# Last graph's attention: half of the units turned over by TensorE in fp32, a quarter with low halves by GpSimd

## The chip, the cores and the metric

One core of a Trainium2 chip runs the whole kernel. The metric is the device time of one execution in microseconds, of which 1977.3 us are the profiled span. TensorE is called PE (PEld its weight loads), VectorE DVE, ScalarE ACT, GpSimd POOL, SyncE SP. The DMAs are issued by SP.

## The reference, cut to what matters

There are 16 graphs of 512 nodes with 384 features. Each goes through two layers of a gated graph network (exponentials of products, masked by the adjacency matrix, then a normalisation and a residual), and after them through one attention with 12 heads of 32 features:

```python
def _L1_gnn_ref(input_graph, adj, Wq, bq, Wk, bk, Wv, bv, beta):
    q = _split_heads(input_graph @ Wq + bq)
    k = _split_heads(input_graph @ Wk + bk)
    v = _split_heads(input_graph @ Wv + bv)
    scores = einsum('bhqd,bhkd->bhqk', q, k) / sqrt(HD)
    scores = scores + beta * adj_e
    scores = where(adj_e > 0, scores, -9e15)
    probs = softmax(scores, axis=-1)
    out = einsum('bhqk,bhkd->bhqd', probs, v)
...
x = _layernorm(x + _L0_gnn_ref(x, adj, ...))
x = _layernorm(x + _L1_gnn_ref(x, adj, ...))
```

The change is in the attention, between the scores and the product with v.

## The kernel before, in words

Most numbers are carried as pairs of fp16: a high half (the number rounded to fp16) and a low half (what is left). The work of the attention is cut into units. A unit is one head and one block of 128 query nodes, so a graph has 48 units, numbered through from 0 to 767 over all graphs. Four units in a row (four heads of one block) fill one bank of head outputs.

One unit goes through these steps. `qk` (L813) is one product on PE, 128x512 scores into one of four PSUM banks (`scores`, SCORES = 4). `masked_scores` (L1140) on VectorE adds the bias and takes the row's maximum. `exp_scores` (L949) on ScalarE writes the exponentials over the scores in the same bank. `p_high` (L958) on ScalarE makes the high half in SBUF (`p_split`), `p_low` (L1146) on VectorE the low half from the bank and the high half. `turn_over` (L643) on SyncE issues one DMA transpose of both halves into `pT`. `pv` (L827, L829) on PE makes eight products of it with v. After four units `sums_of_heads` (L964, ScalarE), `invert` (L1154, VectorE) and `merge` (L1307 to L1316, GpSimd) divide by the sums and add to the rows; a finished row block is normalised (L1160 to L1167, L1320, L1322) and stored (L616). A bank of scores comes free for `qk` of unit s + 4 when `p_low` of unit s is done.

The graphs are staged. In turn n (from -1 to 16) the attention of graph n - 1 runs beside the second layer of graph n and the first of graph n + 1. The turns 1 to 14 have all three and are called turn, number 15 has no first layer (drain), and number 16 has attention alone (last). In the second layer GpSimd multiplies and adds the normalised rows (L1288, L1290), and PE transposes blocks of them in fp32 through the identity matrix (L769).

The order on each engine is written out by hand, as strings: letters for streams of steps, numbers for how many of the stream come next. Each engine works in exactly this order and waits on semaphores. K is the stream of the split, turned and multiplied units (on PE `pv`, on SyncE `turn_over`), F that of the scores, maxima and exponentials, P the bias blocks, M the merges, N the last normalisation, G on PE everything of the layers and projections (on SyncE it is a load of the stacked q and k).

## Time and profile before

| what | us |
|---|---|
| median of three executions | 1978.09 |
| lowest and highest | 1976.64, 1979.24 |
| the profiled execution | 1979.05 |
| its span | 1977.3 |
| PE busy | 1885.1 (95%) |
| DVE busy | 1732.0 (88%) |
| ACT busy | 1633.5 (83%) |
| POOL busy | 1281.6 (65%) |
| mean granted PE clock | 0.969 |

Busy times are the time an engine had an instruction under way. The granted clock is a share of PE's full 2.4 GHz; 0.5 is its lower level, 1.2 GHz. A busy share over the whole span is a mean over stages with different limits, so it does not say by itself which engine sets the time.

### The profile page before, as it was taken

The page shows a single profiled execution, that of the slowest core. Times are in us where ns is not written, and L with a number is a line of the kernel's source. Part 1 is how long each engine was busy: PE and PEld are TensorE (multiplying, and loading weights), DVE is VectorE, ACT ScalarE, POOL GpSimd, SP SyncE. Part 2 cuts the span into 40 slices and gives each one's busy share as a digit, 9 for nine tenths or more (in the row PEclk, how much of TensorE's full clock was granted, in tenths as well). Part 3 has the DMA queues.
Part 4 walks back from the last instruction along what each step waited for, and adds up shares of the span by engine and source line. Part 5 has one row for each costly group of instructions (what it writes and reads, how often), then busy time and mean ns, then how long its engine had stood idle before and what let it go on. Part 6 is the DMA issues. An engine that isn't in the chain of part 4 may idle for free.

```text
span 1977.3 us, 49891 instructions
## 1 busy us (share of the span) xinstructions
PE 1885.1 (95%) x17516; PEld 1268.2 (64%) x17516; DVE 1732.0 (88%) x4175; ACT 1633.5 (83%) x3034; POOL 1281.6 (65%) x1691
## 2 busy tenths in 40 slices
PE   8999999999999999999999999999999999999754
PEld 4566666766666676666667666666766666676532
DVE  4457989898998989899898989989898998989877
ACT  4447898888989888898988889898898989889875
POOL 4274676767667676766767676675766667576533
PEclk9899999999999999999999999999999999999765
DMA  6216999999999999999999999999998999999999
GB/s 197 65 32 136 187 197 191 198 180 187 203 195 193 192 187 192 186 202 191 196 191 191 187 190 195 201 186 192 185 199 183 201 194 194 191 182 186 200 196 172
DMA packets 942874, 361.95 MB, mean 183 GB/s; under 512 B 823968, under 2 KB 917920, under 8 KB 942624
## 3 DMA queue, kind: packets, MB, share of 16 engines
q1 hardware_dynamic: 942624, 358.77, 91.1%
q8 instruction: 139, 2.28, 0.5%
q14 instruction: 111, 0.91, 0.2%
HBM read 119.54 MB, written 37.75 MB: 80 GB/s over the span
## 4 chain that ended last, share of the span: by engine, by line
PE 63%; DVE 11%; POOL 9%; ACT 9%; issue 6%; DMA 2%; DVEq 0%; POOLq 0%; SPq 0%; ACTq 0%
PE work L683 37%; PE scores L813 6%; PE work L754 5%; PE work L756 4%; PE work L755 4%; PE heads_out L827 3%; DVE scores L1140 3%; POOL nat L1288 2%; POOL nat L1290 2%; DVE p_split L1146 2%; ACT scores L949 2%; DMA pT<-p_split 2%; PE heads_out L829 2%; ACT nat L909 1%; ACT p_split L958 1%
## 5 line engine op out<-in xcount | busy, mean ns | idle before, releaser
L949 ACT ACTIVATE scores<-scores,neg_max 128x512 f32<-128x512 f32 x768 | 508.1, 667 | 74.9 <-DVE neg_max L1140 69.4
L1140 DVE CUSTOM_DVE_ANT_0 scores<-scores,bias 128x512 f32<-128x512 f32 x768 | 526.5, 695 | 39.0 <-PE scores L813 34.2
L1146 DVE SCALAR_TENSOR_TENSOR p_split<-scores,p_split 128x512 f16<-128x512 f32 x768 | 519.5, 681 | 45.1 <-ACT p_split L958 43.8
L958 ACT ACTIVATE p_split<-scores 128x512 f16<-128x512 f32 x768 | 458.5, 604 | 12.3 <-DMA pT<-p_split 3.4
L813 PE MATMUL scores<-k_stack,q_stack 96*128 96x512 f16 x768 | 280.7, 394 | 32.0 <-DVE p_split L1146 28.8
L827 PE MATMUL heads_out<-v_sb,pT 128*128 128x66 f16 x3072 | 249.1, 193 | 26.5 <-DMA pT<-p_split 16.3
L827 PEld LDWEIGHTS heads_out<-v_sb,pT 128*128 128x128 f16 x3072 | 216.1, 98 | 64.2 <-DMA pT<-p_split 17.0
L829 PE MATMUL heads_out<-v_sb,pT 128*128 128x34 f16 x3072 | 240.6, 181 | 0.0
L829 PEld LDWEIGHTS heads_out<-v_sb,pT 128*128 128x128 f16 x3072 | 199.0, 97 | 50.1 <-issue 5.3
L1279 POOL TENSOR_TENSOR erow<-erow,adjT_sb 128x512 f32<-128x512 f32 x128 | 170.8, 1335 | 51.5 <-ACT erow L890 51.4
L754 PE MATMUL work<-hl_hi,e_hi 128*128 128x386 f32 x512 | 196.6, 384 | 4.1 <-POOL e_lo L1269 3.6
L1310 POOL TENSOR_TENSOR heads<-heads,inv_sum 128x128 f32<-128x128 f32 x192 | 81.6, 425 | 169.4 <-DVE inv_sum L1154 160.7
L1269 POOL TENSOR_TENSOR e_lo<-erow,e_hi 128x512 fp32r<-128x512 f32 x96 | 122.8, 1279 | 90.3 <-ACT e_hi L895 90.2
L756 PE MATMUL work<-hl_hi,e_lo 128*128 128x386 f32 x512 | 173.4, 339 | 0.0
L755 PE MATMUL work<-hl_lo,e_hi 128*128 128x384 f32 x512 | 172.9, 338 | 0.0
L873 ACT CAST hw_hi<-work 128x512 f16<-128x512 f32 x192 | 114.1, 596 | 50.8 <-PE work L683 50.8
L1023 DVE TENSOR_TENSOR hw_lo<-work,hw_hi 128x512 f16<-128x512 f32 x192 | 129.8, 682 | 24.8 <-ACT hw_hi L873 24.8
L1274 POOL TENSOR_TENSOR hl_lo<-lin_rows,hl_hi 128x384 fp32r<-128x384 f32 x128 | 118.8, 933 | 30.3 <-ACT hl_hi L885 30.2
L683 PE MATMUL work<-hw_hi,xa_hi 128*128 128x128 f16 (+3 forms) x528 | 126.4, 264 | 5.0 <-DVE work L1049 2.8
L1258 POOL TENSOR_SCALAR masked<-bias 128x512 f32<-128x512 f32 x64 | 123.3, 1927 | 9.5 <-DMA bias<-in_adj 3.0
L683 PE MATMUL work<-hw_lo,xa_hi 128*128 128x128 f16 (+3 forms) x528 | 128.8, 264 | 0.0
L683 PE MATMUL work<-hw_hi,xa_lo 128*128 128x128 f16 (+3 forms) x528 | 128.1, 264 | 0.0
(131 smaller groups left out, 5670.6 us busy)
## 6 DMA issues: line engine op xcount, KB each, us to landing
qk_dram<-qk_split SPq DMA_DIRECT2D x96, 256.0 KB, 3.1
q_stack<-qk_dram SPq DMA_DIRECT2D x144, 128.0 KB, 3.0
k_stack<-qk_dram SPq DMA_DIRECT2D x144, 128.0 KB, 3.1
adjT_sb<-in_adjT SPq DMA_DIRECT2D x64, 256.0 KB, 3.1
bias<-in_adj SPq DMA_DIRECT2D x64, 256.0 KB, 3.3
xT_stage<-in_xT SPq DMA_DIRECT2D x48, 256.0 KB, 3.2
rows<-in_x SPq DMA_DIRECT2D x16, 768.0 KB, 5.1
pT<-p_split SPq DMA_TRANSPOSE x768, 3.5
```

The lines of the kernel that those rows point to most:

```text
L683: last = nc.tensor.matmul(dst, a(k), b(k), start=(k == 0 and j == 0), stop=(k == KB - 1 and j == 2))
L754: nc.tensor.matmul(work[b][:, 0:FEAT + 2], e_hi[:, j, cols], hl_hi[:, j, :], start=(j == 0), stop=False)
L755: nc.tensor.matmul(work[b][:, 0:FEAT], e_hi[:, j, cols], hl_lo[:, j, :], start=False, stop=False)
L756: last = nc.tensor.matmul(work[b][:, 0:FEAT + 2], e_lo[:, j, cols], hl_hi[:, j, :], start=False, stop=(j == NB - 1))
L813: nc.tensor.matmul(scores[s % SCORES][:, :], q_stack[0:3 * HD, slot, i * P:(i + 1) * P], k_stack[0:3 * HD, slot, :], start=True, stop=True ...
L827: nc.tensor.matmul(heads_out[:, cols], pT[:, s % TURNED, j, :], v_sb[:, j, h, :], start=(j == 0), stop=False)
L829: last = nc.tensor.matmul(heads_out[:, high], pT[:, s % TURNED, NB + j, :], v_sb[:, j, h, HD:], start=False, stop=(j == NB - 1))
L949: nc.scalar.activation(scores[s % SCORES][:, :], scores[s % SCORES][:, :], ACT.Exp, bias=neg_max[:, s % UNITS:s % UNITS + 1], scale=-1.0). ...
L958: nc.scalar.mul(p_split[:, s % SPLITS, 0, :], scores[s % SCORES][:, :], P_SCALE).then_inc(p_hi_done, 1)
L1140: nc.vector.tensor_tensor_reduce(out=scores[s % SCORES][:, :], in0=scores[s % SCORES][:, :], in1=bias[:, i, :], scale=-1.0 / SCORE_SCALE, ...
L1146: nc.vector.scalar_tensor_tensor(out=p_split[:, s % SPLITS, 1, :], in0=scores[s % SCORES][:, :], scalar=P_SCALE, in1=p_split[:, s % SPLITS ...
L1279: nc.gpsimd.tensor_mul(erow[:, r % E_ROWS, :], erow[:, r % E_ROWS, :], adjT_sb[:, j, :]).then_inc(e_done, 1)
```

## The change

In the last graph (units from LAST = 720 on) the exponentials go to one of four SBUF buffers (`p_whole`, in the place of `adjT_sb`). Of each four units, number 0 and 2 are flipped: PE transposes the exponentials in fp32 into a bank of the layers' work (`flip`), VectorE or ScalarE, by turns, copies them to SBUF (`flat`), and PE multiplies them with v in whole fp32 (`v_whole`, made by GpSimd in the place of `nat`). They have no halves and no DMA transpose. Number 3 is pooled: its exponential comes already scaled, since the logarithm of the scale is added to its maximum (`max_raised`), and GpSimd subtracts the high half. Number 1 goes as before, but from SBUF. In the last but one graph number 3 of each four is pooled too, with its exponential in `xT_stage`. In the last graph a bank of scores comes free when the exponential is taken. The orders of all engines are written anew, in all turns.

```diff
+FLAT = 4
+FLIPPED, POOLED, POOLED_BEFORE = (0, 2), (3,), (3,)
...
+LAST = UNITS * (GRAPHS - 1)
+
+
+def flipped(s):
+
+    return s >= LAST and s % GROUP in FLIPPED
+
+
+def pooled(s):
+
+    return s >= LAST and s % GROUP in POOLED or LAST - UNITS <= s < LAST and s % GROUP in POOLED_BEFORE
+
+
+HALVED = [s for s in range(UNITS * GRAPHS) if not flipped(s)]
+LANE = {s: lane for lane, s in enumerate(HALVED)}
+FLIPS = [s for s in range(UNITS * GRAPHS) if flipped(s)]
+FLAT_VECTOR, FLAT_SCALAR = FLIPS[::2], FLIPS[1::2]
+LOW_BY_VECTOR = {s: at for at, s in enumerate(s for s in HALVED if not pooled(s))}
+LOW_BY_GPSIMD = {s: at for at, s in enumerate(s for s in HALVED if pooled(s))}
...
+    if n == GRAPHS:
+        steps += [("flip", s) for s in FLIPS]
...
+                "W": [("whole", m) for m in range(KB)] if n == GRAPHS else [],
+                "K": named(("lo",), [s for s in units(n, SPLIT_LAG) if s in LOW_BY_GPSIMD]),
...
     TENSOR:
         'last': (
-            "K3 F1 G2 K1 F1 K2 F4 K1 F1 K1 F1 K1 F1 K2 F3 K2 F2 K2 F2 K1 F1 K1 F2 K2 F1 K1 F2 G1 K2 F1 K1 F1 "
-            "K1 F2 K3 F1 K1 F2 K1 F2 K1 F1 K2 F3 K3 F1 K1 F2 K2 F2 K3 F1 K1 F3 K2 F1 K1 F1 K1 F1 K1 F1 K9"
+            "K1 G1 F1 G1 K1 F3 G1 F1 K2 G1 K1 G1 F1 K1 F2 K2 F2 G2 K1 F2 K1 G1 K2 F1 G1 F1 K1 F2 G1 K1 F1 K2 "
+            "F2 G1 K1 F2 G1 K2 F1 K1 G1 F1 K2 F1 K1 F1 K1 F1 G2 F2 K2 G1 F1 K2 F1 G1 F2 K1 G1 F1 K2 G1 K1 F3 "
+            "G1 K2 F1 K2 F2 G1 F1 K2 F1 K1 F1 G1 K1 G1 F2 K2 F1 K2 F1 G2 F2 K4 G2 K8"
         ),
     },
...
     GPSIMD:
         'last': (
-            "P1 M1 P3 N1 M5 N1 M5 N1 M2 N2 M1 N1"
+            "W1 K1 P1 M1 P1 K1 P1 K1 P1 N1 M1 K1 M1 W1 K1 M1 W1 K1 M1 K1 M1 K1 M1 K1 N1 M1 K1 M2 K1 M1 K1 N1 "
+            "M1 K1 N1 M1 N1 M1 N1"
         ),
     },
...
     SYNC:
         'last': (
-            "K7 P1 G1 K1 G1 K9 S2 K3 G1 K5 G1 K3 N1 K22 N5"
+            "K2 P1 G1 K2 G1 K2 S1 K2 S1 K3 G1 K1 G1 K14 N6"
         ),
     },
...
+        p_whole = adjT_sb
+        pT_whole = edge[:, :, :].rearrange("p s (b n) -> p s b n", b=NB)
+        v_whole = nat[:, :, 0:KB * len(FLIPPED) * V_COLS].rearrange("p b (h c) -> p b h c", c=V_COLS)
...
+        def exponentials(s):
+
+            if s >= LAST:
+                return p_whole[:, (s - LAST) % FLAT, :]
+            if pooled(s):
+                return xT_stage[:, LOW_BY_GPSIMD[s] % X_STAGES, :]
+            return scores[s % SCORES][:, :]
...
-                sp.wait_ge(p_lo_done, s + 1)
-                need(sp, pv_done, s - TURNED + 1)
-                sp.dma_start_transpose(out=pT[:, s % TURNED, :, :],
-                                       in_=p_split[:, s % SPLITS, :, :].rearrange("p e k -> p (e k)")
-                                       ).then_inc(turned[s % TURNED], 16)
+                lane = LANE[s]
+                wait_low(sp, s)
+                if lane >= TURNED:
+                    sp.wait_ge(pv_done, HALVED[lane - TURNED] + 1)
+                sp.dma_start_transpose(out=pT[:, lane % TURNED, :, :],
+                                       in_=p_split[:, lane % SPLITS, :, :].rearrange("p e k -> p (e k)")
+                                       ).then_inc(turned[lane % TURNED], 16)
...
-                need(pe, p_lo_done, s - SCORES + 1)
+                if s - SCORES >= LAST or pooled(s - SCORES):
+                    pe.wait_ge(probs_done, s - SCORES + 1)
+                elif s >= SCORES:
+                    wait_low(pe, s - SCORES)
...
+            def flip(s):
+
+                f, b, q = fill(("flip", s))
+                bank_free(f)
+                pe.wait_ge(probs_done, s + 1)
+                for j in range(NB):
+                    last = nc.tensor.transpose(work[b][:, j * P:(j + 1) * P], p_whole[:, (s - LAST) % FLAT, j * P:(j + 1) * P],
+                                               ident[:, :])
+                last.then_inc(work_ready, 1)
...
-                wait_turned(pe, s)
                 cols = slice(c * V_COLS, (c + 1) * V_COLS)
+                if flipped(s):
+                    e = FLIPS.index(s)
+                    at = len(FLIPPED) * m + FLIPPED.index(c)
+                    pe.wait_ge(v_whole_done, at + 1)
+                    wait_emptied(pe, ("flip", s))
+                    for j in range(NB):
+                        last = nc.tensor.matmul(heads_out[:, cols], pT_whole[:, e % FLAT, j, :], v_whole[:, j, at, :],
+                                                start=(j == 0), stop=(j == NB - 1))
+                    last.then_inc(pv_done, 1)
+                    return
+                lane = LANE[s]
+                wait_turned(pe, lane)
...
-                act.wait_ge(max_done, s + 1)
-                nc.scalar.activation(scores[s % SCORES][:, :], scores[s % SCORES][:, :], ACT.Exp,
+                if pooled(s):
+                    act.wait_ge(max_raised, LOW_BY_GPSIMD[s] + 1)
+                else:
+                    act.wait_ge(max_done, s + 1)
+                if s < LAST and pooled(s):
+                    act.wait_ge(xa_done, KB * GRAPHS)
+                    need(act, p_lo_pooled, LOW_BY_GPSIMD[s] - X_STAGES + 1)
+                if s - FLAT >= LAST:
+                    if flipped(s - FLAT):
+                        wait_fill(act, ("flip", s - FLAT))
+                    else:
+                        wait_low(act, s - FLAT)
+                nc.scalar.activation(exponentials(s), scores[s % SCORES][:, :], ACT.Exp,
                                      bias=neg_max[:, s % UNITS:s % UNITS + 1], scale=-1.0).then_inc(probs_done, 1)
+
+            def flat(s):
+
+                f, b, q = fill(("flip", s))
+                e = FLIPS.index(s)
+                wait_fill(act, ("flip", s))
+                if e >= FLAT:
+                    act.wait_ge(pv_done, FLIPS[e - FLAT] + 1)
+                nc.scalar.copy(pT_whole[:, e % FLAT, :, :].rearrange("p b n -> p (b n)"), work[b][:, :]).then_inc(emptied[b], 1)
...
+                if lane >= SPLITS:
+                    wait_turned(act, lane - SPLITS)
+                nc.scalar.mul(p_split[:, lane % SPLITS, 0, :], exponentials(s), 1.0 if pooled(s) else P_SCALE).then_inc(p_hi_done, 1)
...
+                if pooled(s):
+                    some = neg_max[:, s % UNITS:s % UNITS + 1]
+                    dve.wait_ge(max_done, s + 1)
+                    nc.vector.tensor_scalar(some, some, float(np.log(P_SCALE)), None, ALU.add).then_inc(max_raised, 1)
 
             def p_low(s):
-                dve.wait_ge(p_hi_done, s + 1)
-                nc.vector.scalar_tensor_tensor(out=p_split[:, s % SPLITS, 1, :], in0=scores[s % SCORES][:, :], scalar=P_SCALE,
-                                               in1=p_split[:, s % SPLITS, 0, :], op0=ALU.mult,
+                lane = LANE[s]
+                dve.wait_ge(p_hi_done, lane + 1)
+                nc.vector.scalar_tensor_tensor(out=p_split[:, lane % SPLITS, 1, :], in0=exponentials(s), scalar=P_SCALE,
+                                               in1=p_split[:, lane % SPLITS, 0, :], op0=ALU.mult,
                                                op1=ALU.subtract).then_inc(p_lo_done, 1)
+
+            def flat(s):
+
+                f, b, q = fill(("flip", s))
+                e = FLIPS.index(s)
+                wait_fill(dve, ("flip", s))
+                if e >= FLAT:
+                    dve.wait_ge(pv_done, FLIPS[e - FLAT] + 1)
+                nc.vector.tensor_copy(pT_whole[:, e % FLAT, :, :].rearrange("p b n -> p (b n)"), work[b][:, :]).then_inc(emptied[b], 1)
...
+            def p_low(s):
+
+                lane = LANE[s]
+                pool.wait_ge(p_hi_done, lane + 1)
+                nc.gpsimd.tensor_sub(p_split[:, lane % SPLITS, 1, :], exponentials(s),
+                                     p_split[:, lane % SPLITS, 0, :]).then_inc(p_lo_pooled, 1)
+
+            def whole_values(m):
+
+                g = GRAPHS - 1
+                if m == 0:
+                    wait_fill(pool, ("T", g, 1, KB - 1))
+                    nc.gpsimd.memset(v_whole[:, :, :, :], 0.0).then_inc(v_cleared, 1)
+                    pool.wait_ge(v_cleared, 1)
+                    nc.gpsimd.memset(v_whole[:, :, :, 2 * HD:2 * HD + 1], W_SCALE).then_inc(v_ones, 1)
+                    pool.wait_ge(v_ones, 1)
+                wait_emptied(pool, ("v", g, m))
+                for at, c in enumerate(FLIPPED):
+                    h = GROUP * m + c
+                    nc.gpsimd.tensor_add(v_whole[:, :, len(FLIPPED) * m + at, HD:2 * HD], v_sb[:, :, h, 0:HD],
+                                         v_sb[:, :, h, HD:2 * HD]).then_inc(v_whole_done, 1)
```

The strings of the turns -1, 0, turn and drain, and those of ScalarE and VectorE, are left out above; they hold the same steps as before (in drain with the eleven low halves on GpSimd) in another order.

## Rows read from the trace of the kernel before

**Rows 1.** The page's clock line, the span in 40 equal slices, tenths of full speed.
```profile
PEclk9899999999999999999999999999999999999765
```
**Rows 2.** Busy time by stretches: stretch, its length, busy us and instructions, clock, DMA share, GB/s.
```profile
core 0: us, PE busy (x) PEld busy (x) DVE busy (x) ACT busy (x) POOL busy (x), PEclk, DMA share, GB/s
1000.00:1123.00 123.00, 122.06 (x1161) 82.60 (x1159) 114.29 (x277) 107.35 (x203) 84.39 (x111) 1.00 0.97 193
...
1787.00:1884.10 97.10, 82.83 (x853) 55.15 (x852) 89.89 (x223) 81.93 (x154) 61.09 (x79) 0.89 1.03 194
...
1884.10:1958.40 74.30, 40.20 (x414) 22.65 (x411) 60.66 (x152) 55.68 (x102) 19.66 (x40) 0.56 1.04 191
...
1825.00:1850.00 25.00, 17.22 (x169) 13.36 (x166) 23.21 (x64) 22.23 (x42) 12.03 (x17) 0.83 1.19 212
...
1925.00:1950.00 25.00, 14.06 (x144) 7.74 (x144) 20.55 (x51) 18.45 (x35) 5.92 (x14) 0.50 0.98 191
```
**Rows 3.** One instruction per graph, in a stretch each: ns min/median/max, first and last start.
```profile
L1115 DVE SCALAR_TENSOR_TENSOR shift<-moments,factor x1: 251/251/251, 238.4 to 238.4; 128x4 f32<-128x4 f32 x1
...
L1115 DVE SCALAR_TENSOR_TENSOR shift<-moments,factor x1: 778/778/778, 1740.6 to 1740.6; 128x4 f32<-128x4 f32 x1
```
**Rows 4.** Groups from 1884.1 to 1958.4: count | busy us, mean ns | idle before, releasers.
```profile
L1146 DVE SCALAR_TENSOR_TENSOR p_split<-scores,p_split 128x512 f16<-128x512 f32 x43 | 28.8, 684 | 7.3 <-ACT p_split L958 7.1
...
L958 ACT ACTIVATE p_split<-scores 128x512 f16<-128x512 f32 x44 | 25.4, 601 | 3.8 <-DMA pT<-p_split 3.4
L813 PE MATMUL scores<-k_stack,q_stack 96*128 96x512 f16 x46 | 25.3, 564 | 21.1 <-DVE p_split L1146 21.1
```
**Rows 5.** Waits from 1884.1 to 1958.4: us in total, times, longest.
```profile
PE scores L813 <- DVE p_split L1146: 21.1, 21, 1.9
...
PEld heads_out L827 <- DMA pT<-p_split: 7.3, 4, 3.5
```
**Rows 6.** In order of time, SyncE from 1862 and VectorE from 1893: start, us, instruction.
```profile
1882.92 10.21 SPq L643 DMA_TRANSPOSE pT<-p_split  x7
1893.18 0.57 SPq L611 DMA_DIRECT2D bias<-in_adj  x1
...
1901.92 0.70 DVE L1140 CUSTOM_DVE_ANT_0 scores<-scores,bias 128x512 f32<-128x512 f32 x1 [2.28 <-POOL bias L1264]
```
**Rows 7.** PE in order of time at both clocks, then groups of the whole span.
```profile
1778.15 1.25 PE L769 MATMUL work<-ident,nat 128*128 128x128 f32 x8
1779.24 0.19 PE L827 MATMUL heads_out<-v_sb,pT 128*128 128x66 f16 x1
...
1779.69 0.38 PE L813 MATMUL scores<-k_stack,q_stack 96*128 96x512 f16 x1
...
1858.39 3.10 PE L769 MATMUL work<-ident,rows 128*128 128x128 f32 x12
...
L755 PE MATMUL work<-hl_lo,e_hi 128*128 128x384 f32 x512 | 172.9, 338 | 0.0
...
L755 PEld LDWEIGHTS work<-hl_lo,e_hi 128*128 128x128 f32 x512 | 98.0, 191 | 2.5
```
**Rows 8.** Two lines over the span (ns min/median/max), then groups of the first 60 us.
```profile
L1068 DVE TENSOR_TENSOR e_lo<-erow,e_hi x32: 683/993/1750, 34.8 to 1813.5; 128x512 fp32r<-128x512 f32 x32
...
L1269 POOL TENSOR_TENSOR e_lo<-erow,e_hi x96: 1264/1274/1302, 40.2 to 1825.6; 128x512 fp32r<-128x512 f32 x96
...
L1172 DVE TENSOR_SCALAR beta_col<-beta_col 128x1 f32<-128x1 f32 x1 | 0.1, 142 | 0.0
...
L1327 POOL MEMSET below<- 128x128 f32 x1 | 0.2, 205 | 0.0
```
**Rows 9.** VectorE and ScalarE at the end in order of time, and the chain between them.
```profile
1964.43 0.67 DVE L1146 SCALAR_TENSOR_TENSOR p_split<-scores,p_split 128x512 f16<-128x512 f32 x1
...
1965.58 4.63 DMA pT<-p_split
...
1970.80 0.38 ACT L964 COPY sums<-heads_out 128x264 f32<-128x264 f32 x1 [6.50 <-PE heads_out L829]
```

More of the change, by code:

```diff
@@ L178, in streams @@
         return {"H": weights, "X": x, "A": a, "B": b, "Q": proj, "P": biases(n, 2),
-                "F": named(("exp",), units(n, 0)), "K": named(("hi",), units(n, SPLIT_LAG)),
+                "F": named(("exp",), units(n, 0)),
+                "K": [("flat" if s in FLIPS else "hi", s) if s is not None else None
+                      for s in units(n, SPLIT_LAG) if s not in FLAT_VECTOR],
                 "M": named(("sums",), merges(n))}
@@ L182, in streams @@
         return {"H": weights, "A": a, "B": b, "Q": proj, "F": named(("max",), units(n, 0)),
-                "K": named(("lo",), units(n, SPLIT_LAG)), "M": named(("invert",), merges(n)),
+                "K": [("flat" if s in FLIPS else "lo", s) if s is not None else None
+                      for s in units(n, SPLIT_LAG) if s not in LOW_BY_GPSIMD and s not in FLAT_SCALAR], "M": named(("invert",), merges(n)),
                 "N": named(("moments3", "finish"), rows_after(n))}
@@ L202, in streams @@
             "P": biases(n, 1), "S": puts, "G": gets,
-            "K": named(("turn",), units(n, SPLIT_LAG)), "N": named(("store",), rows_after(n))}
+            "K": named(("turn",), [s for s in units(n, SPLIT_LAG) if s not in FLIPS]),
+            "N": named(("store",), rows_after(n))}
 ORDERS = {
@@ L260 @@
         -1: (
-            "H2 A1 H1 A10 H1 A3 H1 A3 H1 A4 H1 A4 H1 A3 H1"
+            "H2 A1 H1 A10 H1 A3 H1 A3 H1 A4 H1 A5 H1 A2 H1"
         ),
@@ L517, in graph_layers @@
         p_lo_done = sem("p_lo_done")
+        max_raised = sem("max_raised")
+        p_lo_pooled = sem("p_lo_pooled")
+        v_cleared = sem("v_cleared")
+        v_ones = sem("v_ones")
+        v_whole_done = sem("v_whole_done")
         turned = [sem(f"turned{i}") for i in range(TURNED)]
@@ L549, in wait_stacked, with wait_turned, wait_low @@
             eng.wait_ge(stacked[side][t % STACKS], 16 * 3 * (t // STACKS + 1))
-        def wait_turned(eng, s):
-            eng.wait_ge(turned[s % TURNED], 16 * (s // TURNED + 1))
+        def wait_turned(eng, lane):
+            eng.wait_ge(turned[lane % TURNED], 16 * (lane // TURNED + 1))
+        def wait_low(eng, s):
+            if pooled(s):
+                eng.wait_ge(p_lo_pooled, LOW_BY_GPSIMD[s] + 1)
+            else:
+                eng.wait_ge(p_lo_done, LOW_BY_VECTOR[s] + 1)
+        def exponentials(s):
[4 more added lines that the diff above has]
+            return scores[s % SCORES][:, :]
         def e_lo_of_row(eng, r):
@@ L822, in pv @@
                     need(pe, summed, s // GROUP)
[L823 removed]
                 cols = slice(c * V_COLS, (c + 1) * V_COLS)
+                if flipped(s):
[10 more added lines that the diff above has]
+                wait_turned(pe, lane)
                 high = slice(c * V_COLS + HD, (c + 1) * V_COLS)
                 for j in range(NB):
[L827 removed]
+                    nc.tensor.matmul(heads_out[:, cols], pT[:, lane % TURNED, j, :], v_sb[:, j, h, :],
                                      start=(j == 0), stop=False)
[L829 removed]
+                    last = nc.tensor.matmul(heads_out[:, high], pT[:, lane % TURNED, NB + j, :], v_sb[:, j, h, HD:],
                                             start=False, stop=(j == NB - 1))
@@ L855, in _ @@
                         qk(*at)
+                    elif kind == "flip":
+                        flip(*at)
                     elif kind == "pv":
@@ L1012, in _ @@
                         p_high(*at)
+                    elif kind == "flat":
+                        flat(*at)
                     elif kind == "sums":
@@ L1224, in _ @@
                         p_low(*at)
+                    elif kind == "flat":
+                        flat(*at)
                     elif kind == "invert":
@@ L1358, in _ @@
                         add_bv(*at)
+                    elif kind == "lo":
+                        p_low(*at)
+                    elif kind == "whole":
+                        whole_values(*at)
                     elif kind == "merge":
```

33 lines of the change are left out of this document (16 added, 17 removed), and 68 rows, old and new, of the table ORDERS.

## The prediction

> **What bounds the kernel now.** I read the clock line of the page first, then the busy time by stretches, the groups of instructions of the last stretch, its waits, and single instructions in order of time.
>
> The clock line [rows 1] is 9 from the third slice to the 37th and 7, 6, 5 in the last three. So there is a long even part and an end of another kind. The stretches [rows 2] say what limits each. In a middle stretch PE is busy 122.06 of 123 us at clock 1.00: the product engine is the bound. One line of VectorE runs once per graph; its first and last showing [rows 3] are at 238.4 and 1740.6 us, 13 turns apart, so a turn takes 1502.2 / 13 = 115.6 us. From 1787 to 1884.1 (the last but one graph's attention beside the last graph's second layer, the turn called drain) PE is busy 82.83 of 97.1, DVE 89.89 (93%), ACT 81.93 (84%), POOL 61.09 (63%): VectorE is nearest to a bound. From 1884.1 to 1958.4 (46 of the last graph's 48 units) nothing but attention is left: DVE 60.66 of 74.3 (82%), ACT 55.68 (75%), PE 40.20 (54%) and the granted clock 0.56, hence mostly the lower level of 1.2 GHz. The DMA share is 1.04. There PE is idle for want of others: its score products wait 21.1 us for the low halves [rows 4, 5], because a bank of scores comes free only when VectorE has read it a second time, and PE's weight loads for the heads wait 7.3 us for transposes [rows 5]. SyncE issues seven transposes in 10.21 us, 1.46 each [rows 6]; a unit takes 74.3 / 46 = 1.62. So the last graph goes by a loop over PE, VectorE and ScalarE, with the transposes close behind.
>
> I work in groups of four units (one stage of four heads). One group takes 74.3 / 11.5 = 6.46 us now.
>
> **The last graph, group by group.** Per group the four high halves become two, the four low halves one on VectorE and one on GpSimd; new are two turnings by PE, one copy out of the bank each on VectorE and ScalarE for the two, and one small addition on VectorE (the raised maximum).
>
> VectorE: now 60.66 / 11.5 = 5.27. Three low halves go at 0.64 each start to start (durations 0.684, [rows 4], overlap by some 0.05): -1.92. One copy of 128x512 comes, priced like a low half: +0.64. The raise: its own 0.142 [rows 8] and a wait for the maximum just ahead of it, behind which everything else on VectorE stands; bounds 0.15 and 0.45, I take 0.30. The low half that stays on VectorE now has both inputs in SBUF. The trace has that form: the e_lo subtraction takes 683 at least, 993 median, 1750 at most, while the low halves from PSUM are at 0.684 [rows 4, 8]. So +0 to +1.07; I take +0.30. Sum 4.59.
>
> The row shows a long operation that is sometimes doubled. The Trainium skill (SBUF — State Buffer, "SBUF: two separate sides") says why: a VectorE operation with two SBUF inputs and a GpSimd operation that reads SBUF lock each other out for the whole instruction. It speaks against this change, which makes one such VectorE operation and one such GpSimd operation in each group. By the rule at its worst, with each waiting out the other, the group would be 4.59 - 0.30 + 1.27 = 5.56; by the median of the row it is what I took.
>
> ScalarE: now 55.68 / 11.5 = 4.84. Two high halves of 0.60 go and one copy of about 0.60 comes [rows 4]: 4.24.
>
> GpSimd: one subtraction of 128x512 at 1.27 [rows 8]. It is 26% busy here [rows 2], 19.66 / 11.5 = 1.71; it becomes 3.0. It is no bound. The six columns of whole values cost a memset of 1584 elements per partition (205 ns for 128 [rows 8]; at that rate at most 2.5 us) and six additions under 0.5 each, 5.5 us in all, once. Its first use is the first turned unit's product, eight units behind its scores, some 13 us: hidden. They stand ahead of the two last bias blocks, for one of which VectorE now waits 2.28 us [rows 6]. That wait comes from the bias load at 1893.18 standing behind the seven transposes on SyncE; the new order issues it after two. I count the stall gone and the 4 us of new work ahead as its bound the other way: -2 to +4, taken as 0 because the lag of VectorE absorbs it.
>
> SyncE: two transposes for four, 2.9 for 5.8. No longer near the bound.
>
> PE, at the upper level: a score product start to start 0.22 (512 columns), 0.88 for four. A unit's eight fp16 products: two units from 1779.24 to 1779.69 [rows 7], 0.22 each; two stay, 0.45. A turning: eight transpositions in 1.25 us of which the last takes 0.27, so 0.14 each; eight per group, 1.12. The fp32 product of a turned unit (128x128 against 66 columns) is nowhere in this trace. From below: the transposition, same weights and more columns, 0.14. From above: the e_hi product with its load one after the other, 0.34 + 0.19 = 0.53 [rows 7], with six times the columns. I take 0.25, nearer to the first since the width is; eight per group are 2.0 (bounds 1.12 and 4.24). Sum 4.45, bounds 3.57 and 6.69. At the lower level everything is longer as the transpositions are: twelve in 3.10 [rows 7], 0.25 for 0.14, a factor 1.76: 7.8.
>
> The clock decides which. In the rows it falls with what PE has to do: 17.22 of 25 us busy at 0.83, 14.06 of 25 at 0.50, always 1.00 where PE is busy 98% or more [rows 2]. With 4.45 of work in under 6 us PE is busier than in either, so I take 0.8: 4.45 / 0.8 = 5.56. That is just above VectorE's 4.59 at the 82 to 93% that it reaches now (5.6 to 4.9). I take 5.6 per group: 11.5 x (6.46 - 5.6) = 9.9 us gained.
>
> The Trainium skill (FP8 and Floating Point Precision, "TensorE Precision Notes") says that true fp32 takes four passes through the array. No row here shows such a product. Were each to cost four transpositions (0.56), the group would be 6.9 at the upper level, longer than today's; this is the third rival's ground.
>
> **The end.** From the last score product at 1958.4 to 1977.3 are 18.9 us. The last low half runs at 1964.43, its transfer 1965.58 to 1970.2, the copy of the sums starts at 1970.80 [rows 9], 6.5 before the end. After the change the last unit is a pooled one: score 0.6, maximum 0.70, exponential 0.67, high 0.60, GpSimd 1.27, transfer some 3.4, product 0.4, and 6.5 again: 14.1. PE in the same time has twelve units of products and two turnings: 6 x 1.0 + 6 x 0.22 + 1.1 = 8.4, then 6.5: 14.9, at the lower level 21. I take 16: 3 gained, from -5 to +2.5.
>
> **The last but one graph.** Eleven low halves leave VectorE (11 x 0.64 = 7.0), eleven raises come (3.3): -3.7 of 89.9, at 93% a gain of 4. GpSimd gets 11 x 1.27 = 14: 75 of 97. Two of them stand inside the last graph's layer chain (between the relu steps and ahead of the second moments) and could lengthen it by 2.5; a bank of a pooled unit comes free one step earlier. Net 3 gained; bounds 6 gained, 4 lost.
>
> **All other turns.** Work is the same, the order of all five engines is another. PE has 0.9 us idle in 123, so at most about 0.9 per turn to gain, and as much to lose where a wait comes up: 14 turns, ±12 at the outside. I take 0.
>
> **Sum.** 9.9 + 3 + 3 = 16 off the profiled execution of 1979.05 (1977.3 and 1.75 around it): 1963. It stands 1 above the median of 1978.09, so 1962.
>
> **Rivals.**
> (a) The fp32 products are light (0.14) and PE keeps up at any clock. VectorE then sets the pace at its 93%: 4.59 / 0.93 = 4.94 per group, 17.5 gained, 5 at the end, 4 in the drain: 1951. For it: the transposition's row, and the waits of rows 5 that all go. Against: the clock at 0.5, at which even 3.57 becomes 6.3.
> (b) The new order costs in the even part. VectorE is at 93% there, and one late wait of 0.8 us per turn, 11 in all, eats most of it: 1973. For it: 99% PE has no slack to hide anything; against: nothing in the work has changed.
> (c) Slower. PE becomes the bound of the last graph: fp32 products of 0.56 make the group 6.9 even at the upper level, +5; at the end six such units take 2.24 each, 13.4 + 2.4 + 6.5 = 22.4, +3.5; less 3 of the drain and with no other saving +5.5: 1984. It decides from the point where PE's group passes 6.46, a product of 0.50 at full clock or 0.18 at the lower level throughout. Against it: a PE that is always busy has had clock 1.00 everywhere.
>
> **How the numbers follow.** Forecast, 1955 to 1970: 0.50. (a) 0.20. (b) 0.16, of it 0.07 within 0.2%. (c) 0.14, of it 0.04 within 0.2% and 0.10 slower. About 0.2% (4 us) is what a measurement of this kernel can tell. Faster 0.50 + 0.20 + 0.09 = 0.79, same 0.11, slower 0.10. The range 1946 to 1980 leaves out the far ends of (a) and (c).
>
> **What would show it.** In the profile after: DVE under 57 us and 48 maxima in about 65 us; the granted clock of the last 75 us above 0.7; PE busy there 85% or more; score products waiting for low halves under 8 us; the low half on VectorE between 0.7 and 1.2; the fp32 product start to start near 0.25 at the upper level; 115.6 per turn unchanged. An fp32 product of 0.5, a turn of 116.5 or more, or a last group still at 6.4 would prove it wrong.

## The result and the profile after

The changed kernel takes 1966.2 us (median of 4, 1965.6 to 1967.5) against 1978.7 us (4 runs) for the kernel before on the same chip: a ratio of 0.9933, interval 0.9918 to 0.9949, or 12.5 us less. The forecast was 1962 in a range of 1946 to 1980. The sum was near the truth, but only because a gain that I took too small and a loss that I took as nothing met in it.

The page of the changed kernel, its clock line against [rows 1]:

```profile
span 1964.3 us, 50135 instructions
...
PE 1904.5 (97%) x17612; PEld 1291.2 (66%) x17612; DVE 1747.0 (89%) x4163; ACT 1608.9 (82%) x3022; POOL 1321.3 (67%) x1723
...
PEclk9899999999999999999999999999999999999889
```

The last three digits were 7, 6, 5 and are 8, 8, 9: the granted clock no longer falls away at the end. To compare piece by piece I cut both traces at the same work: the score product of unit 672 (attention of the last but one graph begins), of unit 720 (the last graph's attention begins), the last score product, and the end. First the kernel before, then the changed one; the columns are those of [rows 2].

```profile
1779.70:1877.60 97.90, 84.15 (x858) 55.49 (x855) 91.59 (x229) 84.65 (x159) 59.02 (x78) 0.90 1.01 192
1877.60:1958.40 80.80, 45.55 (x459) 25.34 (x456) 66.16 (x164) 60.17 (x111) 25.79 (x46) 0.59 1.06 193
```

```profile
1789.80:1888.80 99.00, 86.82 (x857) 56.95 (x854) 90.29 (x230) 87.18 (x163) 74.14 (x92) 0.88 1.00 195
1888.80:1946.00 57.20, 51.00 (x525) 42.14 (x525) 52.87 (x145) 49.50 (x93) 39.92 (x59) 0.94 0.84 159
1946.00:1964.30 18.30, 9.75 (x105) 9.02 (x105) 9.62 (x26) 6.12 (x12) 10.49 (x21) 0.74 0.56 137
```

| piece | before | after | gained | forecast |
| --- | --- | --- | --- | --- |
| to unit 672 (turns -1 to 14) | 1779.7 | 1789.8 | -10.1 | 0 |
| unit 672 to 720 | 97.9 | 99.0 | -1.1 | 3 |
| unit 720 to the last score product | 80.8 | 57.2 | 23.6 | 9.9 |
| from there to the end | 18.9 | 18.3 | 0.6 | 3 |

The groups of the last graph's stretch in the changed kernel, against [rows 4]:

```profile
L1252 DVE CUSTOM_DVE_ANT_0 scores<-scores,bias 128x512 f32<-128x512 f32 x45 | 30.6, 698 | 2.5 <-PE scores L879 2.4
...
L906 PE MATMUL heads_out<-nat,edge 128*128 128x66 f32 x144 | 19.9, 284 | 0.0
L879 PE MATMUL scores<-k_stack,q_stack 96*128 96x512 f16 x48 | 17.5, 401 | 2.5 <-ACT adjT_sb L1049 2.1 <-DVE p_split L1263 0.4
...
L1450 POOL TENSOR_TENSOR p_split<-adjT_sb,p_split 128x512 f16<-128x512 f32 x10 | 12.1, 1215 | 7.8 <-ACT p_split L1068 7.8
L1263 DVE SCALAR_TENSOR_TENSOR p_split<-adjT_sb,p_split 128x512 f16<-128x512 f32 x10 | 8.8, 876 | 0.0
L1274 DVE COPY edge<-work 128x512 f32<-128x512 f32 x11 | 7.5, 684 | 0.0
L1258 DVE TENSOR_SCALAR neg_max<-neg_max 128x1 f32<-128x1 f32 x11 | 1.7, 154 | 0.4
```

The 21.1 us that the score products waited for low halves [rows 4, 5] are 0.4. VectorE is busy 52.87 of 57.2 us (92%) and had 82% of its old stretch. A group of four units takes 57.2 / 11.75 = 4.87 us (47 intervals between 48 products).

### The profile page after: what moved, and what is told of

The parts are those of the page before. It is cut to its first block, busy times and chain, and to the rows that moved or that the text cites. A ratio compares the mean times of both kernels' runs of the same rounds, so it can differ in the third digit from the quotient of the medians.

```text
span 1964.3 us, 50135 instructions
## 1 busy us (share of the span) xinstructions
PE 1904.5 (97%) x17612; PEld 1291.2 (66%) x17612; DVE 1747.0 (89%) x4163; ACT 1608.9 (82%) x3022; POOL 1321.3 (67%) x1723
## 3 DMA queue, kind: packets, MB, share of 16 engines
q8 instruction: 139, 2.28, 0.5%
## 4 chain that ended last, share of the span: by engine, by line
PE 56%; DVE 17%; ACT 14%; issue 9%; POOL 3%; DMA 2%; SPq 0%; DVEq 0%; ACTq 0%; POOLq 0%
PE work L746 30%; PE scores L879 5%; PE work L817 5%; PE work L819 4%; DVE scores L1252 4%; PE work L818 4%; DVE p_split L1263 3%; PE heads_out L914 3%; ACT p_split L1068 2%; ACT scores L1049 2%; DVE erow L1173 2%; DVE hw_lo L1135 2%; ACT nat L998 2%; ACT work L1021 2%; PE heads_out L916 2%
## 5 line engine op out<-in xcount | busy, mean ns | idle before, releaser
L1049 ACT ACTIVATE scores<-scores,neg_max 128x512 f32<-128x512 f32 x708 | 470.5, 671 | 67.0 <-DVE neg_max L1252 66.8
L1263 DVE SCALAR_TENSOR_TENSOR p_split<-scores,p_split 128x512 f16<-128x512 f32 x708 | 477.9, 682 | 35.8 <-ACT p_split L1068 33.6
L1068 ACT ACTIVATE p_split<-scores 128x512 f16<-128x512 f32 x708 | 422.4, 608 | 6.6 <-DMA pT<-p_split 1.1
L879 PE MATMUL scores<-k_stack,q_stack 96*128 96x512 f16 x768 | 276.0, 385 | 11.9 <-DVE p_split L1263 4.6
L914 PEld LDWEIGHTS heads_out<-v_sb,pT 128*128 128x128 f16 x2976 | 211.8, 98 | 44.8 <-issue 8.7
L916 PEld LDWEIGHTS heads_out<-v_sb,pT 128*128 128x128 f16 x2976 | 192.3, 97 | 50.7 <-issue 1.3
L1407 POOL TENSOR_TENSOR erow<-erow,adjT_sb 128x512 f32<-128x512 f32 x128 | 165.5, 1293 | 35.2 <-ACT erow L979 35.2
L1438 POOL TENSOR_TENSOR heads<-heads,inv_sum 128x128 f32<-128x128 f32 x192 | 77.4, 403 | 131.0 <-DVE inv_sum L1280 120.4
L1397 POOL TENSOR_TENSOR e_lo<-erow,e_hi 128x512 fp32r<-128x512 f32 x96 | 123.1, 1283 | 62.0 <-ACT e_hi L984 60.9
L1411 POOL TENSOR_TENSOR deviation<-var_floor,half 128x4 f32<-128x4 f32 x32 | 33.0, 1030 | 173.1 <-DVE var_floor L1194 173.1
```

The lines of the kernel that those rows point to most:

```text
L879: nc.tensor.matmul(scores[s % SCORES][:, :], q_stack[0:3 * HD, slot, i * P:(i + 1) * P], k_stack[0:3 * HD, slot, :], start=True, stop=True ...
L914: nc.tensor.matmul(heads_out[:, cols], pT[:, lane % TURNED, j, :], v_sb[:, j, h, :], start=(j == 0), stop=False)
L916: last = nc.tensor.matmul(heads_out[:, high], pT[:, lane % TURNED, NB + j, :], v_sb[:, j, h, HD:], start=False, stop=(j == NB - 1))
L1049: nc.scalar.activation(exponentials(s), scores[s % SCORES][:, :], ACT.Exp, bias=neg_max[:, s % UNITS:s % UNITS + 1], scale=-1.0).then_inc( ...
L1068: nc.scalar.mul(p_split[:, lane % SPLITS, 0, :], exponentials(s), 1.0 if pooled(s) else P_SCALE).then_inc(p_hi_done, 1)
L1263: nc.vector.scalar_tensor_tensor(out=p_split[:, lane % SPLITS, 1, :], in0=exponentials(s), scalar=P_SCALE, in1=p_split[:, lane % SPLITS, 0 ...
```

## The experiments

Each was run beside the kernel before on its own chip. Orders are the strings that give each engine its sequence of steps.

**Old orders in the turns, and new orders alone.** The turns lost 10 us although their work is the same. Either the rewritten strings did it, or something that the new code adds in every turn.

```diff
 (after, its turns)      -ORDERS[engine][-1, 0, 'turn'] new   +as in the kernel before
 (before, its turns)     -ORDERS[engine][-1, 0, 'turn'] old   +as in the changed kernel
```

> The changed kernel with the order strings of the turns -1, 0 and turn (1 to 14) put back to those of before, on all five engines; drain and last stay new. In the traces a steady turn takes 115.6 us before and 116.5 after, 0.88 more, 12 in all. Theory A, the new strings themselves cost it: about 1954, and a steady turn of 115.6. Theory B, the cost comes with something else of the change (other waits, more semaphores, the part of the kernel behind them): about 1966, a turn of 116.5.

> The kernel of before with nothing but the new order strings in the turns -1, 0 and turn. Theory A (the strings cost): about 1978.7 + 12 = 1990.5. Theory B: about 1978.7. If the strings only pay together with the new drain (work shifted over the border of the turns), this one is worse than 1990 while the kernel with the old strings and the new drain gains less than 12.

Measured: 1956.2 against 1979.9 (ratio 0.9879, 0.9864 to 0.9893) and 1991.2 (1.0054, 1.0039 to 1.0068). The sum of the two, -23.7 and +11.4, is -12.3, the change's -12.5 within the intervals. So the rewritten strings of the turns cost some 11 us and everything else gains some 24. A steady turn (one shift instruction to the next, twelve turns apart) takes 115.6 us before [rows 3], 116.5 in the changed kernel, 115.8 with the old strings and 116.5 with the new ones alone. Theory A holds in both runs.

**Which parts of the rest pay.** Three kernels put the last graph's change together piece by piece, all with the old orders ahead of it.

```diff
-FLIPPED, POOLED, POOLED_BEFORE = (0, 2), (3,), (3,)
+FLIPPED, POOLED, POOLED_BEFORE = (), (), ()          # only the exponentials in SBUF, old orders
+FLIPPED, POOLED, POOLED_BEFORE = (0, 2), (), ()      # and the turned units
+FLIPPED, POOLED, POOLED_BEFORE = (0, 2), (3,), ()    # and a quarter to GpSimd, in the last graph alone
```

> Old orders everywhere; the last graph's exponentials go to SBUF and a bank of scores comes free at the exponential, but all 48 units keep both halves and the DMA transpose. Theory E, VectorE's load bounds the last graph: no gain, rather a loss, since its low half with two SBUF inputs took 0.87 in the changed kernel for 0.68, up to 48 x 0.19 = 9: 1978 to 1988. Theory F, the bank loop bounded it (21 us of PE waits for low halves): 1970 or less.

> As h3_last_only (old orders up to drain), but nothing is pooled in the last graph: numbers 0 and 2 of four are flipped, numbers 1 and 3 keep both halves by VectorE, whose low half of number 3 stands behind the maximum two units on; GpSimd has no low half and VectorE no raise. Theory G: VectorE has 12 low halves more (0.64 to 0.87 each) and 12 raises less (0.3), +4 to +7 against h3: 1964 to 1967. Rival: the hand-over to GpSimd and its collisions with VectorE's low half from SBUF cost what they save: 1960, and VectorE's low halves at 0.69 for 0.87.

> The change in the last graph alone: old strings up to and with drain, nothing pooled in the last but one graph, new strings and the flipped and pooled units in the last graph (the low half of unit 719 is moved to VectorE, one place ahead in its order). Theory C, the last graph gives what its stretch shows in the traces (48 scores in 65.5 us instead of 75.9, the end 0.5 shorter): 1978.7 - 11 = 1967.7, and the other 14 us of the gain belong to the drain turn. Theory D, the 14 us in front of the last graph's first unit come from the last turn too (its units run ahead because banks come free at the exponential), the drain's own part is about 3: about 1957.

Measured: 1976.4 (0.9979, 0.9970 to 0.9989), 1965.4 (0.9925, 0.9911 to 0.9940) and 1959.9 (0.9893, 0.9876 to 0.9909), against 1979.9, 1980.3 and 1979.9. The first alone opens the loop over the bank and gains 3.5 us only, more than theory E allows and less than F asks. Its groups and waits in the last graph's stretch (1878.8 to 1956):

```profile
L1258 DVE SCALAR_TENSOR_TENSOR p_split<-adjT_sb,p_split 128x512 f16<-128x512 f32 x44 | 30.8, 716 | 6.1 <-ACT p_split L1063 6.0
...
L909 PE MATMUL heads_out<-v_sb,pT 128*128 128x66 f16 x178 | 20.0, 216 | 32.5 <-DMA pT<-p_split 16.8 <-ACT sums L1069 15.3
```

```profile
PEld heads_out L909 <- DMA pT<-p_split: 26.0, 23, 3.0
```

PE's weight loads wait 26.0 us for transposes, before 7.3 [rows 5]: the bank was not the only loop. The transposes stood close behind it, as the seven in 10.21 us of [rows 6] say. The turned units halve them, and take half of the low halves off VectorE too; both together brought 11 us more. Which of the two it was these runs don't part. A quarter of the low halves on GpSimd brought 5, nearer to theory D than to C; by the traces the last graph's stretch fell from 66.1 to 61.2 us with it. The last but one graph's share with its own order (h3_last_only against h1_old_turns, 1959.9 to 1956.2) is some 4. The intervals of these two ratios overlap; their traces agree with it, 61.2 us of that stretch against 56.9.

**Is it PE that sets the pace now?** Every turned unit transposes its four blocks twice, which adds work to PE alone.

```diff
-for j in range(NB):
+for j in [*range(NB), *range(NB)]:
```

> As h1_old_turns, with each turning over on PE made twice (four more transpositions into the same bank in each of 24 flips, 24 x 0.57 = 13.7 us of PE work at the upper clock). Theory G (VectorE alone sets the pace, PE has room): at most 3 more, 1959. Theory H (PE, VectorE and ScalarE near the bound together): PE's 51.2 us of 57.0 become 65, so at least 8 more, 1964 to 1970.

Measured: 1958.0 against 1980.3 (0.9889, 0.9874 to 0.9904), 2 us more than the same kernel without it, with intervals that overlap. Its stretch of the last graph, beside that of h1_old_turns:

```profile
1877.30:1938.20 60.90, 57.30 (x612) 51.10 (x613) 53.49 (x146) 50.02 (x92) 40.30 (x60) 0.97 0.82 155
```

```profile
1880.20:1937.20 57.00, 51.18 (x525) 42.27 (x526) 52.96 (x146) 49.55 (x93) 39.99 (x59) 0.94 0.90 161
```

Ninety-six more transpositions, 0.14 us each at the upper level by [rows 7], are 13.4 us of work. From its first score product to its last, the last graph took 60.9 us for 57.0; the medians are 2 us apart. So 2 to 4 us were paid for 13, between the at most 3 of theory G and the 8 of H. PE had room, and the granted clock rose from 0.94 to 0.97. PE alone does not set the pace without the extra work; with it, PE is busy 94% and VectorE 88%, and it has begun to.

**The raise.** The raised maximum goes; the exponentials of GpSimd's units are left without the factor.

```diff
-if pooled(s):
-    nc.vector.tensor_scalar(some, some, float(np.log(P_SCALE)), None, ALU.add).then_inc(max_raised, 1)
```

> As h1_old_turns, but the maximum of the pooled units is not raised: VectorE's small addition (154 ns and a wait for its own maximum, 12 in the last graph and 11 in the one before) is left out, ScalarE's exponential waits for the maximum itself, and the halves of the pooled units are unscaled (the factor falls out again in the division by the sums). Theory G, VectorE sets the last graph's pace (92% busy): 12 x 0.3 = 3.6 less, 1952.5; its 11 in the drain turn are hidden behind the layer chain. Theory H, three engines at 87 to 92% bound it together and none alone: under 1.5 less, about 1955.

Measured: 1954.1 against 1980.3 (0.9866, 0.9852 to 0.9881), some 2 us less than with it. The intervals of the two overlap. By the traces the last graph is 0.3 us shorter (56.7 for 57.0) and the last but one's stretch 0.3 (98.6 for 98.9); the rest lies ahead of unit 672, where there is no raise, so it is scatter. The 24 raises, for which I had taken 0.30 us each, cost under 1 us by that, 2 us at most. The time lies between the two theories, and the stretch speaks for H: eleven raises are 1.7 us of VectorE's work in the last graph's stretch, and without them it is 0.3 shorter. VectorE, busy 90% of it then, does not set the pace alone either.

**What in the strings costs.** One engine's old string among the four new ones, to find whose it is:

> As h2_new_turns (the kernel of before with the new strings of the turns), but GpSimd keeps its old string in turn. In the steady turn of h2 VectorE is busy 2.0 us more, all of it in operations that read SBUF only: the last scaling of the rows 0.94 for 0.52, the e_lo subtraction 1.36 for 0.92. Theory I, these meet GpSimd's operations because of where GpSimd's new string puts them: VectorE back to 107 per turn, the turn near 115.6, 1980. Theory J, they meet because VectorE's and PE's strings moved: still 1990. A slow turn for want of a good fit of the strings, over 1990, would say that a string counts only with the others.

Measured: 2079.2 (1.0513, 1.0482 to 1.0544). GpSimd's old string among new ones costs 88 us more than the new set: its steps come in an order for which the others' are not laid out, and PE is busy 1213.9 of 1300 us in the middle. So these strings could not be judged one engine at a time. The trace of this kernel has something else, though. The scaling of the rows and the e_lo subtraction, which theory I names, are short in it, while VectorE waits for GpSimd instead:

```profile
L1166 DVE TENSOR_SCALAR rows<-rows,moments,factor 128x384 f32<-128x384 f32 x44 | 22.2, 504 | 42.3 <-POOL factor L1321 42.3
L1067 DVE TENSOR_TENSOR e_lo<-erow,e_hi 128x512 fp32r<-128x512 f32 x21 | 14.5, 692 | 0.1
```

So how long these two take goes with where GpSimd's steps stand, and theory I is right on that; its forecast of the time, 1980, is not. I compared what each instruction takes in the other kernels. Groups of the twelve steady turns, the kernel before and then the changed one:

```profile
L1167 DVE TENSOR_SCALAR rows<-rows,moments,factor 128x384 f32<-128x384 f32 x48 | 25.2, 524 | 0.0
```

```profile
L1293 DVE TENSOR_SCALAR rows<-rows,moments,factor 128x384 f32<-128x384 f32 x48 | 45.0, 937 | 0.0
L1180 DVE TENSOR_TENSOR e_lo<-erow,e_hi 128x512 fp32r<-128x512 f32 x24 | 32.6, 1358 | 0.0
```

The same instructions on the same tiles; the scaling went from 524 to 937 ns, the e_lo subtraction from 918 (24 of them, 22.0 us) to 1358. The two are among the few of VectorE that have all their big operands in SBUF. In order of time, VectorE and GpSimd in one turn of the changed kernel:

```profile
640.29 1.26 POOL L1392 TENSOR_TENSOR bias<-bias,masked 128x512 f32<-128x512 f32 x1 [1.22 <-ACT bias L1079]
...
640.60 1.17 DVE L1293 TENSOR_SCALAR rows<-rows,moments,factor 128x384 f32<-128x384 f32 x1
641.70 0.68 DVE L1263 SCALAR_TENSOR_TENSOR p_split<-scores,p_split 128x512 f16<-128x512 f32 x1
...
655.70 1.27 POOL L1407 TENSOR_TENSOR erow<-erow,adjT_sb 128x512 f32<-128x512 f32 x1 [1.69 <-ACT erow L979]
656.16 1.36 DVE L1180 TENSOR_TENSOR e_lo<-erow,e_hi 128x512 fp32r<-128x512 f32 x1
656.93 0.91 POOL L1435 TENSOR_TENSOR heads<-sums 128x128 f32<-128x128 f32 x1
```

The scaling begins 0.31 us into a GpSimd operation and ends 0.22 after it; e_lo begins 0.46 into one and the GpSimd operation behind it, 0.46 elsewhere in this kernel, takes 0.91. The p_split operation that reads PSUM has its usual 0.68, but it begins when the GpSimd operation has ended and shows nothing. The whole trace does: between 70 and 1750 us, 243 such operations begin inside a GpSimd TENSOR_TENSOR of over 0.35 us and take 682 ns on average, and the 411 others take 682 too. The Trainium skill (SBUF — State Buffer, "SBUF: two separate sides") calls the shared pair of ports "an exclusive lock", held for the whole instruction by whichever engine began first. The trace agrees for e_lo, with two SBUF inputs. The scaling has one large input, in SBUF like its output; the same section of the Trainium skill covers it only if it runs in what it calls a 2-port mode, which no row here tells, but its 1.17 us does what the rule says.

That is a theory of 2.0 us per turn on VectorE: (1307.3 - 1283.4) / 12. The next two kernels are the kernel before with the new strings, and move single steps of VectorE out of the collisions. First the two scalings that collide are moved by two steps of VectorE's string; then e_lo too, by one row of the layer chain.

```diff
-"... N1 F2 B1 F1 N1 K1 B1 K1 ..."   +"... N1 F2 B1 F1 K1 B1 N1 K1 ..."
-"... K1 Q1 F1 K1 N1 K1 F1 ..."      +"... K1 Q1 N1 F1 K2 F1 ..."
```

```diff
-(engine == SCALAR or step[3] == 1): steps.append(("E", g, l, step[3] - 1))
+(engine == SCALAR or step[3] == 2): steps.append(("E", g, l, step[3] - 1 if engine == SCALAR else 0))
```

> As h2_new_turns, with two steps of VectorE's string in turn moved: the last scaling of two row blocks (fp32, SBUF to SBUF), one two steps later, one two steps earlier, each past an operation or two of VectorE. In h2 and in the changed kernel these two take 1.17 and 1.43 us for 0.47, and each time end just as a GpSimd operation with SBUF inputs ends that started before them. Theory K, such collisions are what the new strings cost: VectorE's line falls from 0.94 to near 0.52 on average (20 us over 12 turns), and the turn from 116.45 to 115.7 or so, 1991 to about 1982. Theory L, the new places of PE's and VectorE's products cost it, collisions or not: the line falls and the time stays within 2 of 1991.

> As h12_moved, and VectorE's e_lo subtraction of each layer (two per turn) stands one row later in its chain, behind the next diagonal copy and masked product, some 1.0 us later. In h12 it still takes 1.36 us for 0.68 both times, as it begins inside a GpSimd product with two SBUF inputs. Theory K (collisions cost): its mean falls to 1.0 or less and the turn from 116.17 towards 115.9, 1986.5 to about 1983. Theory L: the mean falls and the turn stays within 0.1 of 116.17.

Measured: 1986.5 against 1979.6 (1.0035, 1.0022 to 1.0048) and 1977.8 against 1980.5 (0.9986, 0.9976 to 0.9996); the new strings untouched stand at 1.0054. In the first the scaling fell from 937 to 556 ns, 18 us of VectorE's work in twelve turns, and the time by some 5 instead of the 9 of theory K, more than the 2 of theory L; in the second e_lo fell by 11 us in twelve turns and the time by 9, where 3.5 were expected. The groups of the second:

```profile
L1166 DVE TENSOR_SCALAR rows<-rows,moments,factor 128x384 f32<-128x384 f32 x48 | 25.1, 522 | 0.0
L1067 DVE TENSOR_TENSOR e_lo<-erow,e_hi 128x512 fp32r<-128x512 f32 x24 | 21.7, 906 | 0.0
```

A turn goes from 116.48 to 116.17 and to 115.61, against 115.58 before. The moves, four VectorE steps a turn, give back all that the rewritten strings had cost. How PE felt it is seen best at e_lo. Its waits over the twelve turns, new strings and then with the steps moved:

```profile
PE work L768 <- DVE v_sb L1129: 4.8, 12, 0.4
PE work L682 <- DVE xb_lo L1122: 3.9, 12, 0.3
PE work L682 <- DVE work L1048: 2.3, 12, 0.2
```

```profile
PE work L768 <- DVE v_sb L1129: 4.8, 12, 0.4
PE work L682 <- DVE xb_lo L1122: 3.6, 11, 0.3
```

One wait, once a turn, is gone. All of PE's idle time in these turns adds up to 15.8 and 11.3 us (before 11.8), so 4.5 of the 10.4 us between the two is idle time that its rows show. The rest hides in its busy time, since a product's row (0.33 us) is longer than the step from one start to the next (0.16). Counted from start to start, all that stands over the usual step of each kind of product (by more than 0.06 us) is 47.9 us with the new strings, 45.3 with the scalings moved and 38.2 with e_lo moved too (before 40.4). Of that, 8.0, 8.0 and 0 stand before the product `work<-hw_hi,xa_hi`. In h2_new_turns:

```profile
824.13 1.36 DVE L1067 TENSOR_TENSOR e_lo<-erow,e_hi 128x512 fp32r<-128x512 f32 x1
...
826.10 0.33 DVE L1048 COPY_PREDICATED work<-below,work 128x128 f32<-128x128 int32 x1
```

```profile
825.95 0.33 PE L682 MATMUL work<-w_hi,xa_lo 128*128 128x384 f16 x1
826.48 0.23 PE L682 MATMUL work<-hw_hi,xa_hi 128*128 128x128 f16 x1 [0.20 <-DVE work L1048]
```

PE waits until VectorE's masked copy (L1048) has emptied a bank, and e_lo stands ahead of that copy. The move puts e_lo behind it. That shortens e_lo by 0.45 us on average, and it also takes the whole 1.36 us out of PE's way. So what is shown is that the places of four VectorE steps a turn cost the time; how much of it is the collision and how much the place in front of PE's bank, these two runs don't part. For that GpSimd's operation would have to move and e_lo stay.

**Together.** The last two kernels put together what paid. One is h5_no_raise with the new strings of turn -1; the other is the changed kernel with all its new strings, these moves and no raise.

> h5_no_raise with the new strings of turn -1 as well (0 and turn stay old). At the first graph's row shift the new strings were ahead by 1.0 to 1.9 us (129.8 for 131.7), half of it lost again by the next. If the start's lead holds through the even turns: 1953; if the next turn takes it back: 1954, as h5.

> The changed kernel with all its new strings, with h12's and h14's three moves on VectorE and without the raise (h5). If the parts add up: 1966.2 - 12 (collisions gone, a turn of 115.6) - 2 (no raise) = 1952, level with or a little under h5_no_raise (old strings, 1954.1). If the moves fit only the old drain (VectorE's e_lo also stands later in the drain turn's chain, ahead of the layer chain's end): 1955 to 1960.

Measured: 1954.8 against 1979.6 (0.9889, 0.9860 to 0.9919) and 1953.2 against 1980.5 (0.9873, 0.9842 to 0.9905). The strings of turn -1 give nothing. The second does what old strings without the raise did (0.9866): about 27 us under the kernel before and, by the ratios, some 12 under the changed one. The parts add up to 1 us.

## Why the prediction came out as it did

**The last graph: right in kind, too small by 14 us.** Work sizes held. A written fp32 product was taken at 0.25 us. In this row of the changed kernel eight instructions, two for each of a turned unit's four products, take 1.00 at the upper level.

```profile
1912.64 1.00 PE L906 MATMUL heads_out<-nat,edge 128*128 128x66 f32 x8
```

That is 0.25 each with the end of the last one. From start to start, as the other terms of that sum were counted, it is 0.21: the next product starts 0.84 us after the first of the eight. The remaining low half was taken at 0.94 with its collision and is 0.876, the copy 0.684, GpSimd's half 1.215 for 1.27. The base failed, and the step that makes PE the bound.
- The base. 6.46 per group came from a stretch that begins 6.5 us after unit 720, which leaves out two slow units. From unit 720 itself the old pace is 80.8 / 11.75 = 6.88. On that base the forecast's own 5.6 would have gained 15. The other 8.6 us are the new pace, 4.87 for 5.6.
- The clock and PE's time. I took 0.8 for the clock and divided all of PE's work by it: 4.45 / 0.8 = 5.56. With PE busy 51.0 of 57.2 us, 0.94 was granted, and PE's work is 51.0 / 11.75 = 4.34 per group. PE has room below 4.87, and 13 us more work on it cost 2 to 4.
- What sets the pace in its place. VectorE is the busiest, at 92%. That is rival (a) to the number: 4.94 per group in its text, 4.87 measured. Its own ground, products of 0.14, did not come, so the number is in part luck. It was given 0.20 because I held 3.57 us of work at a clock of 0.5 against it, when the trace itself said that a busier PE gets the higher level. That VectorE's load counts is shown: a quarter of the low halves taken off it brought the stretch from 66.1 to 61.2 us. That it alone sets the pace is not: eleven raises fewer brought 0.3, and ScalarE, busy 87%, was not tested.

**The turns: taken as nothing, cost 10.** That is rival (b) to the number, 0.8 per turn and 11 in all; measured 0.9 and 10.1. Its one late wait a turn is in the traces several shorter ones. I gave it 0.16 with the argument that "nothing in the work has changed". The sign I had named for being wrong, a turn of 116.5 or more, came in by a hair's breadth (116.46, rounded). The failed step: I costed an order by what it holds, and asked of no moved VectorE step what it would then stand beside on GpSimd and in front of for PE. The row that warned was in my own argument: e_lo at 683 to 1750 ns [rows 8] was priced for one operation of the last graph, when 72 operations of the two kinds stand on VectorE in the twelve steady turns.

**Unit 672 to 720: 3 forecast, -1 seen.** VectorE was taken as near the bound at 93%. With the old strings in the turns this stretch is 98.9 us (before 97.9), and 99.0 with nothing pooled in it. VectorE makes 47 low halves in it without the pooling and 36 with it. What changes are PE's waits: for low halves 7.2 us without and 4.5 with the pooling, but with it 3.4 us come that were not there, for the load of the last graph's q and k (h3_last_only and h1_old_turns). So the chain of the last graph's second layer has taken VectorE's place ahead of unit 720; that is read, not tested. What the pooling here gave, some 4 us, shows up later, as 56.9 for 61.2 us in the last graph's own stretch.

**The end: 3 forecast, 0.6 seen.** The forecast had 14.1 at best and took 16. The chain of waits of the changed kernel:

```profile
1950.67 0.81 DVE p_split L1263
1951.51 3.34 DMA pT<-p_split
...
1954.89 0.24 PE heads_out L914
...
1955.41 1.79 PE heads_out L906 x8
...
1957.57 0.39 ACT sums L1074
```

The forecast took its path through the last unit, a pooled one; the measured path does not go there. The transfer in it is that of unit 765, whose low half VectorE makes. GpSimd's last half lands at 1956.25, when PE is still at the unit between the two. Up to the transfer it is 5.5 us, not 3.8: units stand in a queue on VectorE. The transfer is 3.34 for 3.4. Then the products: I took 0.4, and from 1954.89 to 1957.57 they are 2.68, because a turned unit's eight instructions stand between the fp16 ones and run at the lower level, 1.79 for the 1.00 above. PE had been idle for 0.86 us before them, and the clock granted from 1954.90 to 1957.60 is 0.50. The last 6.7 were taken as 6.5.

**Slower (c) fell.** It needed fp32 products of 0.50 or more; they are 0.21, and 13 us of extra PE work cost 2 to 4. Its other limit, 0.18 at the lower level throughout, does not follow from its own sum: (6.46 / 1.76 - 2.45) / 8 is 0.15.

**The bias wait** of 2.28 [rows 6] is gone from the stretch: VectorE's idle time before scores is 2.5 us, put down to PE for 2.4.

**Signs.** In: DVE 52.9 us (forecast under 57), the clock of the last 75 us 0.89 (over 0.7), waits for low halves 0.4 (under 8), low half 0.88 (0.7 to 1.2), fp32 product 0.21 (near 0.25). Out: 48 maxima in about 65 us (57.2), PE busy 85% of the last 75 us (60.26, or 80%; it is 89% of the 57.2 alone), a turn unchanged at 115.6 (116.46).

**Open.** How much of the 10 us is the collisions and how much e_lo's place ahead of the copy that PE waits for; what bounds the stretch from unit 672 to 720; whether VectorE alone or with ScalarE sets the last graph's pace; whether the new strings of the other engines are worth anything; and whether it was the transposes or VectorE that the turned units relieved.

## What to carry to other kernels

A rewritten order of the same work is a change with its own price: run it alone on the old kernel before giving its cost to anything else. Where PE is idle 46% of a stretch at a low granted clock, as here, work moved onto it can cost less than its rows at that clock say: here the granted clock rose from 0.59 to 0.94 with it. Ask then which engine is the next bound. And where a loop over one buffer is opened, look at the queue close behind it: here that loop alone was worth 3.5 us of 24. A step that one engine makes just ahead of one that another engine waits for is in the way with its whole length, collision or not.

## What the hardware showed that I had not expected

A VectorE scaling with one SBUF tensor in and out, 0.52 us by itself, takes 1.17 when it begins inside a GpSimd operation that reads SBUF, and 937 ns as a mean over 48; 243 operations with a PSUM input that begin so keep their 0.68. A GpSimd operation that begins inside VectorE's e_lo goes from 0.46 to 0.91. The fp32 product of 128x128 against 66 columns is 0.21 us from start to start at the upper level and 0.44 at the lower (0.84 / 4 and 1.75 / 4). And with 96 more transpositions in a stretch of some 57 us the granted clock was 0.97 for 0.94.
